# Maxima over the partitions: from GpSimd to a transposition on TensorE and a reduction on VectorE

**Trace summary.** The page is one execution under the profiler, slowest core; times in us unless marked ns, Lnnn a source line. Parts: engine busy times, 40 slices in busy tenths (PEclk is TensorE's granted clock), DMA queues, the critical chain, the costliest instruction groups (busy, mean ns, idle before and its releaser), DMA issues. The chain is left out here.

```text
span 732.5 us, 13472 instructions; the slowest of 8 cores (722.9 to 732.5 us)
## 1 busy us (share of the span) xinstructions
PE 503.6 (69%) x4830; PEld 433.2 (59%) x4830; DVE 484.2 (66%) x1084; ACT 434.4 (59%) x751; POOL 233.0 (32%) x257
## 2 busy tenths in 40 slices
PE   0473699898999999889619988887100038439884
PEld 0462688787888887667409987876100037127662
DVE  0543578888897876666425753999988935536872
ACT  0732588787887788756315544886946723336551
POOL 0330355656667564131200003534007802400000
PEclk9965789999999999999859999988655566555997
DMA  5368846766666566333240000000000056896100
GB/s 127 92 158 165 245 115 154 158 145 146 143 157 153 124 149 154 59 85 107 76 157 1 1 0 1 0 1 0 0 0 0 0 129 141 140 177 129 43 7 11
DMA packets 61429, 66.88 MB, mean 91 GB/s; under 512 B 28832, under 2 KB 58677, under 8 KB 59445
## 3 DMA queue, kind: packets, MB, share of 16 engines
q1 hardware_dynamic: 57789, 62.32, 37.8%
q10 hardware_dynamic: 3576, 3.71, 2.1%
HBM read 48.06 MB, written 17.96 MB: 90 GB/s over the span
## 5 line engine op out<-in xcount | busy, mean ns | idle before, releaser
L876 DVE TENSOR_REDUCE b_S<-b_S 100x8 f32<-100x800 f32 x64 | 63.6, 994 | 31.2 <-PE b_S L538 31.2
L714 ACT CAST b_qs<-b_ST 16x400 bf16<-16x400 f32 x128 | 56.0, 483 | 42.3 <-PE b_ST L563 41.4
L723 ACT ACTIVATE b_p<-b_ST 100x400 f32<-100x400 f32 x128 | 57.4, 500 | 8.7 <-PE b_ST L538 7.8
L72 PE MATMUL h_ST<-w_gate_high,h_oq_high 128*100 128x256 f32 x24 | 8.6, 359 | 77.8 <-DVE h_oq_low L1669 77.7
L997 POOL TENSOR_TENSOR b_rstd<-b_ve,neg_half 100x1 f32<-100x1 f32 x32 | 17.8, 557 | 120.2 <-DVE b_ve L907 120.2
L72 PEld LDWEIGHTS h_ST<-w_gate_high,h_oq_high 128*100 128x100 f32 x24 | 5.3, 220 | 78.4 <-DVE h_oq_low L1669 78.4
L535 PE MATMUL b_S<-b_pad_rhs,ones_ident 101*100 101x400 bf16 x128 | 44.5, 348 | 9.1 <-issue 9.1
L72 PE MATMUL c_P<-c_xhigh,c_w_up_high 128*128 128x400 f32 x96 | 36.8, 383 | 17.4 <-ACT up L1128 10.0
L538 PEld LDWEIGHTS b_S<-b_ks,b_qs 96*100 96x100 bf16 x512 | 44.0, 131 | 6.5
L538 PE MATMUL b_S<-b_ks,b_qs 96*100 96x100 bf16 x512 | 46.1, 214 | 0.0
L538 PEld LDWEIGHTS b_ST<-b_qs,b_ks 112*100 112x100 bf16 x512 | 42.5, 127 | 6.1
(11 more groups left out here) (334 smaller groups left out, 1780.1 us busy)
## 6 DMA issues: line engine op xcount, KB each, us to landing
b_qs<-scratch_q SPq DMA_DIRECT2D x16, 400.0 KB, 7.4
scratch_k<-b_kp SPq DMA_DIRECT2D x8, 600.0 KB, 5.2
b_ks<-scratch_k SPq DMA_DIRECT2D x8, 600.0 KB, 6.8
scratch_q<-b_qp SPq DMA_DIRECT2D x8, 600.0 KB, 3.8
b_ks<-scratch_k SPq DMA_DIRECT2D x8, 400.0 KB, 8.2
b_qs<-scratch_q SPq DMA_DIRECT2D x16, 200.0 KB, 4.9
scratch_xn1T<-xnT SPq DMA_DIRECT2D x28, 100.0 KB
up<-scratch_xn1T SPq DMA_DIRECT2D x7, 400.0 KB, 8.0
```

The lines of the kernel that those rows point to most:

```text
L72: last = nc.tensor.matmul(out, left[a](c), right[b](c), start=(n == 0), stop=(n == len(terms) - 1))
L714: nc.scalar.copy(qs[t // G % 2][STACK:ROWS, HALF * h + 4 * b:HALF * h + 4 * b + 4, t % G * T:(t % G + 1) * T], ST[(4 * t + 2 * h) % len(ST ...
L723: nc.scalar.activation(p[r][:, :, :].rearrange("p j n -> p (j n)"), ST[n % len(ST)][0:T, 0:4 * T], ACT.Exp).then_inc(p_ready, 1)
L876: dve.tensor_reduce(top.rearrange("p (a j) -> p a j", a=2), SC[:, :, 0:4 * T].rearrange("p a (j n) -> p a j n", n=T), AX_X, ALU.max)\
```

**Old kernel.**

| what | before |
|---|---|
| median of 3 runs | 738.09 us (735.73 to 742.15) |
| the profiled execution's own time | 734.33 us |
| its span on the slowest core (core 7) | 732.5 us (cores: 722.9 to 732.5) |
| PE busy | 503.6 us, 69% |
| DVE busy | 484.2 us, 66% |
| ACT busy | 434.4 us, 59% |
| POOL busy | 233.0 us, 32% |

**Task.**

```python
def act_qdq(x):
    qmax = 2.0 ** (ACT_BITS - 1) - 1.0
    scale = jnp.maximum(jnp.max(jnp.abs(x)) / qmax, 1e-12)
    return jnp.clip(jnp.round(x / scale), -qmax - 1.0, qmax) * scale
...
x = act_qdq(x)
up = act_qdq(x @ lpbq_dequant(w_up).T)
gate = act_qdq(x @ lpbq_dequant(w_gate).T)
sig = fixed_qdq_u16(jax.nn.sigmoid(gate))
gate = act_qdq(gate * sig)
o = act_qdq(gate * up)
return o @ lpbq_dequant(w_down).T
```

**Change tried.** The four `partition_all_reduce` on GpSimd go. TensorE transposes the column `part`, repeated over 128 columns by a stride of zero, into a PSUM bank, so that each partition holds all 128 values in a row, and VectorE takes the maximum along the row. The products of the FFN use six of the eight PSUM banks (`BANKS`), and bank 6 takes the transpositions. The second one stands in TensorE's program after four products of the up phase.

```diff
...
@@ -1046,6 +1045,8 @@
         go, uo = [pair(t) for t in places[:RING]], [pair(t) for t in places[RING:2 * RING]]
         loaded = [sem(f"loaded{t}") for t in range(NG)]
         down_high, down_low = sem("down_high"), sem("down_low")
+        BANKS = 6
+        spread_mm = sem("spread_mm")
         (part_max, all_max, chain, scaled, rounded, xi_ready, x_high, xq_ready, xq_again_high, xq_again, mm, out_ready, maxed,
          w_high, w_low, gate_scaled, gi_ready, sg_ready, sq_ready, ga_act, ga_dve, gs_ready, gs_max, both_scaled, go_ready,
          uo_act, uo_dve, uo_pool, o_ready, o_max) = [sem(n) for n in (
@@ -1069,10 +1070,6 @@
 
             @block.gpsimd
             def _(pool):
-                def greatest_of_all(n, a, b):
-                    pool.wait_ge(part_max, n + 1)
-                    nc.gpsimd.partition_all_reduce(sc["max"][:, a:b], sc["part"][:, a:b], 128, RMAX).then_inc(all_max, 1)
-
                 def split_again(t):
 
                     pool.wait_ge(mm, FC * (NG + t - 1))
@@ -1080,28 +1077,30 @@
                     pool.wait_ge(xq_again_high, t + 1)
                     pool.tensor_tensor(xq[t % 2][1][:, :, :], x(t), xq[t % 2][0][:, :, :], ALU.subtract).then_inc(xq_again, 1)
 
-                greatest_of_all(0, 0, 1)
-                split_again(0)
-                split_again(1)
-                greatest_of_all(1, 1, 2)
-                for t in range(2, NG):
+                for t in range(NG):
                     split_again(t)
 
                 pool.wait_ge(mm, FIRST)
                 pool.tensor_copy(w_gate[0][:, :], ffw["w_down"][:, :]).then_inc(down_high, 1)
                 pool.wait_ge(down_high, 1)
                 pool.tensor_tensor(w_gate[1][:, :], ffw["w_down"][:, :], w_gate[0][:, :], ALU.subtract).then_inc(down_low, 1)
-                pool.wait_ge(down_low, 1)
-                greatest_of_all(2, 2, 4)
                 pool.wait_ge(both_scaled, 1)
                 for k in range(CH):
                     if turn(k) == BY_POOL:
                         wait_from_one(pool, o_ready, k - RING + 1)
                         pool.tensor_scalar(uo[k % RING], chunk(up, k), sc["inv"][:, 2:3], None, ALU.mult).then_inc(uo_pool, 1)
-                greatest_of_all(3, 4, 5)
 
             @block.tensor
             def _(pe):
+                def spread(n, a, b):
+
+                    pe.wait_ge(part_max, n + 1)
+                    for i in range(a, b):
+                        last = transpose(nc, P_[:, BANKS, (i - a) * 128:(i - a + 1) * 128],
+                                         sc["part"][:, i:i + 1].to_broadcast([128, 128]), keep["ident"][:, :])
+                    last.then_inc(spread_mm, 1)
+
+                spread(0, 0, 1)
                 for phase, w in enumerate((w_gate, w_up)):
                     if phase:
                         pe.wait_ge(w_low, 1)
@@ -1109,10 +1108,14 @@
                         pe.wait_ge((xq_ready, xq_again)[phase], t + 1)
                         for m in range(FC):
                             j = FIRST * phase + FC * t + m
-                            wait_from_one(pe, out_ready, (j - 8) // 2 + 1)
+                            if phase and t == 0 and m == 4:
+                                spread(1, 1, 2)
+                            wait_from_one(pe, out_ready, (j - BANKS) // 2 + 1)
                             parts = [lambda c, a=a: w[a][:, c * FF + m * 128:c * FF + (m + 1) * 128] for a in range(2)]
-                            split_product(nc, P_[:, j % 8, 0:GT], parts,
+                            split_product(nc, P_[:, j % BANKS, 0:GT], parts,
                                           [lambda c, a=a: xq[t % 2][a][:, c, :] for a in range(2)], C).then_inc(mm, 1)
+                spread(2, 2, 4)
+                spread(3, 4, 5)
 
             @block.scalar
             def _(act):
@@ -1125,7 +1128,7 @@
 
                     j = FIRST * phase + FC * t + m
                     act.wait_ge(mm, j + 2)
-                    nc.scalar.activation((gate, up)[phase][:, m:m + 2, cols(group(phase, t))], P_[:, j % 8:j % 8 + 2, 0:GT],
+                    nc.scalar.activation((gate, up)[phase][:, m:m + 2, cols(group(phase, t))], P_[:, j % BANKS:j % BANKS + 2, 0:GT],
                                          ACT.Abs if phase and t else ACT.Copy, scale=sc["scale"][:, 0:1]).then_inc(out_ready, 1)
 
                 def sigmoid(k):
@@ -1174,8 +1177,15 @@
                     done[0] += 1
                     dve.wait_ge(chain, done[0])
 
+                def greatest_of_all(n, a, b):
+
+                    dve.wait_ge(spread_mm, n + 1)
+                    dve.tensor_reduce(sc["max"][:, a:b], P_[:, BANKS, 0:(b - a) * 128].rearrange("p (i n) -> p i n", n=128),
+                                      AX_X, ALU.max).then_inc(all_max, 1)
+                    dve.wait_ge(all_max, n + 1)
+
                 dve.tensor_reduce(sc["part"][:, 0:1], keep["absmax"][:, :], AX_X, ALU.max).then_inc(part_max, 1)
-                dve.wait_ge(all_max, 1)
+                greatest_of_all(0, 0, 1)
                 dve.tensor_scalar(sc["scale"][:, 0:1], sc["max"][:, 0:1], 1.0 / QMAX, 1e-12, ALU.mult, ALU.max)\
                     .then_inc(scaled, 1)
                 dve.wait_ge(scaled, 1)
@@ -1243,7 +1253,7 @@
                         dve.tensor_tensor(w_up[1][:, :], ffw["w_up"][:, :], w_up[0][:, :], ALU.subtract).then_inc(w_low, 1)
                 dve.wait_ge(maxed, NG)
                 dve.tensor_reduce(sc["part"][:, 1:2], sc["stat"][:, 0, :], AX_X, ALU.max).then_inc(part_max, 1)
-                dve.wait_ge(all_max, 2)
+                greatest_of_all(1, 1, 2)
                 then(dve.tensor_scalar(sc["scale"][:, 1:2], sc["max"][:, 1:2], 1.0 / QMAX, 1e-12, ALU.mult, ALU.max))
                 then(dve.reciprocal(sc["inv"][:, 1:2], sc["scale"][:, 1:2]))
                 then(dve.tensor_scalar(sc["unit"][:, 0:1], sc["scale"][:, 1:2], 1.0 / 65536.0, None, ALU.mult))
@@ -1262,7 +1272,7 @@
                 dve.wait_ge(gs_ready, CH)
                 then(dve.tensor_reduce(sc["part"][:, 2:3], sc["stat"][:, 1, :], AX_X, ALU.max))
                 dve.tensor_reduce(sc["part"][:, 3:4], sc["stat2"][:, 0:CH], AX_X, ALU.max).then_inc(part_max, 1)
-                dve.wait_ge(all_max, 3)
+                greatest_of_all(2, 2, 4)
                 then(dve.tensor_scalar(sc["scale"][:, 2:3], sc["max"][:, 2:3], 1.0 / QMAX, 1e-12, ALU.mult, ALU.max))
                 then(dve.tensor_scalar(sc["scale"][:, 3:4], sc["max"][:, 3:4], sc["unit"][:, 0:1], None, ALU.mult))
                 then(dve.tensor_scalar(sc["scale"][:, 3:4], sc["scale"][:, 3:4], 1.0 / QMAX, 1e-12, ALU.mult, ALU.max))
@@ -1281,7 +1291,7 @@
                 dve.wait_ge(o_max, PER)
                 dve.wait_ge(o_ready, CH)
                 dve.tensor_reduce(sc["part"][:, 4:5], sc["stat2"][:, 0:CH], AX_X, ALU.max).then_inc(part_max, 1)
-                dve.wait_ge(all_max, 4)
+                greatest_of_all(3, 4, 5)
                 then(dve.tensor_scalar(sc["scale"][:, 4:5], sc["max"][:, 4:5], sc["unit"][:, 1:2], None, ALU.mult))
                 then(dve.tensor_scalar(sc["scale"][:, 4:5], sc["scale"][:, 4:5], 1.0 / QMAX, 1e-12, ALU.mult, ALU.max))
                 then(dve.reciprocal(sc["inv"][:, 4:5], sc["scale"][:, 4:5]))
```

More of the change, by code:

```diff
@@ L21 @@
 AX_X = mybir.AxisListType.X
-RMAX = bass.bass_isa.ReduceOp.max
 CORES = 8
```

**Outcome.** Faster: a run takes 3.2% less time than it did.

The kernel after the change takes 715.23 us (median of 4 runs, 714.56 to 726.47) beside 737.44 us before (735.73 to 742.15): a ratio of 0.9684, 95% interval 0.9648 to 0.9719, so 3.2% faster, 22.2 us by the medians and 23.3 us by the ratio. In the run of 726.47 us the cores of one die had a lower granted clock (0.82 to 0.84, beside 0.85 to 0.87 on the others), so it stands outside the ratio.

What follows compares the result with a forecast made beforehand. The prediction saw the FFN's chain through VectorE standing 21.3 us at four maxima, awaiting GpSimd's reductions. Gains of 6.5, 5, 3 and 1.5 us less 0.5 us lost made about 15.5 us: 722.5 us, range 715 to 731 us.

Steps and rivals of the forecast that it cites:

- First maximum: At the FFN's first maximum, VectorE's wait of 7.9 us becomes 1.2 us; about 6.5 us gained.
- Second maximum and the start of up: Up starts at once; TensorE's 3.63 us idle and part of its slow-clock start go; about 5 us gained.
- The stretch behind it, bound by VectorE: Behind the second maximum, VectorE, busy 41.1 of 42 us at the end, hands gains on; no gain of its own.
- Third maximum: At the FFN's third maximum, where the chain stood 0.6 us, 0.5 us lost.
- Last products: If GpSimd also stood still before its first share of the last products, some microseconds more; counted as 1.5 us.
- Fourth maximum: At the FFN's fourth maximum, where the chain stood 4.1 us, 3 us gained.
- The other side: Gate phase with six banks: TensorE stands 0.93 us longer behind each of 24 evictions, 22 us lost, 745 us; doubted.

**Why the prediction was right in kind and short in size.**

The prediction was 722.5 us, in a range of 715 to 731 us. The measured gain is 22.2 us by the medians (737.44 to 715.23 us), 23.3 us by the ratio of 0.9684, which puts the time at 714.1 us, just below the range; about 15.5 us were forecast. The main cause of the outcome: GpSimd no longer stands still around a custom reduction. Before, its timeline had idle times of 5.77 to 7.33 us without a visible reason ahead of the second and fourth reductions and ahead of the first ordinary subtraction or scaling behind the first, second and third; VectorE's chain waited 21.3 us for the reductions themselves, and 5.00 us more for a late scaling. With only the reduction replaced by an ordinary GpSimd operation (no maximum over the partitions, eight banks, nothing moved to TensorE) the kernel took 709.54 us beside 735.55 us, 3.75% less: moving the work to TensorE is not what gains, being rid of the custom operation is.

Point by point, by the stretches of the changed stage, the first FFN, on core 7 (220.67 us before, 198.97 us after, 21.70 us gained), with the eight cores where core 7 is not like the rest:

- First maximum: 6.5 us forecast, 7.0 us measured (8.09 to 1.08 us). Gate behind it took 1.3 us more on core 7 (62.09 to 63.38 us), but that is scatter: over the eight cores it took 61.5 to 63.5 us before and 61.4 to 63.4 us after. Core 7's clock at the start fits it. After the change TensorE, idle before but for the one transposition, stayed at a granted clock of 0.50, the lower of its two levels (1.2 GHz), until 380 us, 5.8 us behind its first product. Before, idle for 13.75 us, it had 0.96, nearly the upper level (2.4 GHz), in the three microseconds from 386 us on, which began 2.8 us behind its first product. Within the kernel before it varies as well: core 1, with its first product at the same time, had 0.68 in them.
- Second maximum and the start of up: 5 us forecast, 5.1 us measured (14.46 to 9.34 us from the reduction to one column to VectorE's first instruction on the sigmoid). The maximum itself gained 7.6 us, but VectorE then waits 2.28 us for ScalarE, as TensorE's products set the pace. With one unread reduction put back at the start of the stage the subtraction comes 6.73 us late, TensorE idles 3.04 us, and the second maximum takes 6.00 us in place of 1.19 us, so that the time was 3.9 us above the changed kernel's by the ratios.
- The stretch behind it, bound by VectorE: nothing was forecast. Core 7 gained 2.9 us (86.53 to 83.63 us), and all of it is VectorE's busy time, 84.65 to 81.79 us for the same 93 instructions; by the medians of the eight cores it is 0.9 us (84.6 to 83.6 us). VectorE's instructions can be longer while GpSimd splits an input. Two equal ones and the split beside the second, timeline of core 7 after the change:

```profile
456.45 0.98 DVE L1237 SCALAR_TENSOR_TENSOR t_w_up<-t_w_gate 128x800 int16<-128x800 int16 x1
...
459.25 2.10 POOL L1078 TENSOR_TENSOR c_xlow<-up,c_xhigh 128x800 fp32r<-128x800 f32 x1
...
459.52 2.67 DVE L1237 SCALAR_TENSOR_TENSOR t_w_up<-t_w_gate 128x800 int16<-128x800 int16 x1
```

  Before, GpSimd's subtraction for the third group of columns started at 457.90 us, in this stretch, held up by 6.99 us behind the second reduction; after, it is done at 439.50 us, ahead of it. That the gain comes from this is read from the traces by exclusion, since no run took that one standstill back alone: with an unread reduction put back at the start of the stage, or ahead of the last products, the stretch stayed at 83.6 to 83.8 us on all eight cores. Two things of opposite sign meet in it. With eight banks and no custom reduction it took 82.7 us by the median, 1.9 us less than before; the six banks take 1.0 us of that back. The Trainium skill, in "SBUF — State Buffer", section "SBUF: two separate sides", says that VectorE and GpSimd share one pair of ports, which one instruction, on VectorE's side for example one with two inputs in SBUF, holds for its whole length. The trace agrees: the instruction of 2.67 us has two such inputs (the same tile twice), and it ends 0.84 us behind the split (462.19 and 461.35 us), where alone it took 0.98 us.
- Third maximum: 0.5 us lost by the forecast, 0.6 us measured (1.00 to 1.62 us).
- Last products: here the forecast was most wrong. It counted 1.5 us, as a mere chance that GpSimd "also stood still" there; measured are 5.4 us (42.00 to 36.56 us), and over the eight cores the time of the products went from 41.8 to 42.5 us down to 36.5 to 36.6 us. The standstill behind the third reduction was 6.92 us, and 5.00 us of it were VectorE's. With one unread reduction put back at this place alone it was 6.81 and 4.19 us, the products took 41.19 us, and the time was 5.8 us above the changed kernel's by the ratios. The step that failed is to have read the standstill at one place (7.33 us ahead of a subtraction) and not to have charged it in full at the next place of the same kind.
- Fourth maximum: 3 us forecast, 3.1 us measured (6.50 to 3.36 us).

So the mechanism was right, and the term that carries the miss is the one for the last products, 1.5 us for 5.4 us; the stretch bound by VectorE was put at nothing and gave 0.9 us by the medians, 2.9 us on core 7. The other side, 22 us lost to six banks, did not come: with six banks alone the kernel before took 738.65 us beside 735.55 us, 0.32% more (0.04 to 0.59%).

The Trainium skill, in "GPSIMD Engine Reference", section "2.1 Instruction dispatch", says that the first call of a freshly loaded GpSimd routine pays some 6 us with no instruction in the profile that shows it. The trace agrees at two places, 5.77 and 5.97 us ahead of the second and fourth reductions; ahead of the first it shows more, 10.63 us. The Trainium skill tells nothing there of a cost on the way back, which on the cores shown here was 6.73 to 7.33 us. What GpSimd does in these times no trace here shows; they show when it stands still, and that it does not with ordinary operations alone.

The Trainium skill, in "GPSIMD Engine Reference", section "4.1 Engine selection", sends a reduction along the partitions to GpSimd. For one or two columns in this kernel the measurement decides otherwise at three of the four places: 1.1 to 1.2 us over TensorE and VectorE, where GpSimd's way took 8.1, 8.8 and 4.2 us. At the third, where 39.24 us of idle time hide the standstill ahead, GpSimd's way is the shorter, 1.00 us beside 1.62 us, but its standstill behind follows.

**What to carry to other kernels.**

A custom operation on GpSimd among ordinary ones is to be priced at both its ends, in this kernel 6 us or more ahead of it and some 7 us ahead of the next subtraction or scaling, whatever its own 0.38 us say; whoever waits for either end pays. Idle time of GpSimd hid the end ahead of the reduction where 39 to 40 us of it came before, but 43.81 us of it behind a reduction did not hide the other end, which came with the next subtraction. If such a wait has been found once in a trace, go through every place of the same kind and charge each, before looking at the engine that the work could move to.

**What had not been expected of the hardware.**

- The standstill behind a reduction is not worked off in idle time: 43.81 us behind an unread reduction did not contain it, and a cast ran right behind a reduction (449.74 and 450.00 us) without it, while subtractions and scalings paid 6.73 to 7.33 us.
- The standstill ahead of the first reduction, while the DMA engines were loading (share 0.81), was the longest and the least steady in the kernel before: GpSimd's idle time there was 10.2 to 12.9 us on the eight cores, beside 5.7 to 6.1 us ahead of the second and fourth. That the loads lengthen it was not tested, and they cannot be all: with six banks alone, core 6 stood 8.88 us ahead of the fourth at a DMA share of 0.00.
